# Rotation sums moved to VectorE at each group's first unit, in an attention kernel with a routed feed-forward block

**Profile.** One profiled execution on the slowest core, in us unless ns is written; L12 is line 12 of the kernel. 1 busy time (PEld: TensorE's weight loads), 2 busy tenths in 40 slices (PEclk: granted clock), 3 DMA queues, 4 the chain that ended last, 5 costly groups with the idle time before them and its releaser, 6 DMA issues.

```text
span 1140.9 us, 21240 instructions
## 1 busy us (share of the span) xinstructions
PE 1058.2 (93%) x6960; PEld 667.2 (58%) x6960; DVE 814.3 (71%) x1982; ACT 559.5 (49%) x821; POOL 786.1 (69%) x445
## 2 busy tenths in 40 slices
PE   3989997798999899989999999989998999899997
PEld 3889995445656455655564556555655565555453
DVE  7999988668666766676667666776677767767533
ACT  4645544554454445444544454445444544445544
POOL 3456635677777667776777677767776777678764
PEclk9999999799999899999999999999999999899999
DMA  5553226242124212421242124212422241212100
GB/s 197 171 163 104 101 91 187 66 112 57 38 57 130 75 39 56 130 74 38 56 130 74 38 56 129 57 55 56 111 65 66 56 111 56 74 38 56 39 2 19
DMA packets 61830, 92.05 MB, mean 81 GB/s; under 512 B 23234, under 2 KB 41028, under 8 KB 61260
## 3 DMA queue, kind: packets, MB, share of 16 engines
q1 hardware_dynamic: 61772, 91.37, 28.3%
HBM read 47.57 MB, written 16.78 MB: 56 GB/s over the span
## 4 chain that ended last, share of the span: by engine, by line
PE 65%; DVE 7%; issue 4%; ACT 3%; POOL 2%; DMA 1%; SPq 1%; DVEq 0%; ACTq 0%; POOLq 0%
PE a_bank_s L1375 17%; PE a_bank_o L1398 17%; PE a_bank_f L1298 9%; PE a_bank_f L110 7%; PE a_bank_d L1411 5%; PE a_bank_m L1344 5%; PE a_bank_s L1385 5%; DVE a_scanned L1158 3%; PE a_bank_f L1286 2%; DVE kept_work L1128 2%; ACT kept_qs L1080 1%; DVE kept_work L1122 1%; PE a_bank_d L1353 1%; DVE a_qsin L1123 1%; DMA kept_xT<-scratch_xt 1%
## 5 line engine op out<-in xcount | busy, mean ns | idle before, releaser
L1158 DVE CUSTOM_DVE_ANT_0 a_scanned<-a_bank_m,a_alibi 128x512 bf16<-128x512 f32 x502 | 326.2, 687 | 237.2 <-PE a_bank_m L1344 234.9
L1080 ACT ACTIVATE kept_qs<-a_bank_s 128x1024 f32<-128x1024 f32 x256 | 262.2, 1024 | 325.6 <-PE a_bank_s L1385 302.8
L970 POOL TENSOR_TENSOR a_psum<-a_psum,kept_qs 128x1024 f32<-128x1024 f32 x126 | 301.2, 2390 | 16.2 <-ACT kept_qs L1080 9.4
L966 POOL TENSOR_TENSOR a_psum<-kept_qs 128x1024 f32<-128x1024 f32 x64 | 153.2, 2393 | 212.2 <-ACT kept_qs L1080 107.4
L1375 PE MATMUL a_bank_s<-a_q,a_k 64*128 64x512 f32 x1536 | 244.3, 423 | 22.6 <-ACT kept_qs L1080 21.5
L1398 PE MATMUL a_bank_o<-kept_qs,a_v 128*64 128x512 f32 x1024 | 255.8, 615 | 1.5 <-ACT kept_outs L1034 1.3
L1375 PEld LDWEIGHTS a_bank_s<-a_q,a_k 64*128 64x128 f32 x1536 | 128.8, 186 | 146.4 <-issue 66.5
L1398 PEld LDWEIGHTS a_bank_o<-kept_qs,a_v 128*64 128x64 f32 x1024 | 63.9, 138 | 123.7 <-issue 110.5
L1344 PE MATMUL a_bank_m<-a_k,a_q 64*128 64x512 f32 x502 | 103.1, 405 | 6.3 <-DVE a_mx L1158 5.7
L1385 PE MATMUL a_bank_s<-a_qrow,a_krow 64*128 64x512 f32 x512 | 102.3, 395 | 0.0
L955 POOL TENSOR_TENSOR a_ol<-kept_outs,a_oh 128x512 fp32r<-128x512 f32 x64 | 82.8, 1294 | 14.8 <-ACT a_oh L1051 14.6
(11 more groups left out here) (201 smaller groups left out, 1762.3 us busy)
## 6 DMA issues: line engine op xcount, KB each, us to landing
a_alibi<-in_alibi SPq DMA_DIRECT2D x32, 512.0 KB, 3.9
kept_work<-a_qsin SPq DMA_DIRECT2D x124, 128.0 KB, 2.3
kept_xT<-scratch_xt SPq DMA_DIRECT2D x16, 512.0 KB, 5.7
kept_xT<-scratch_xt SPq DMA_DIRECT2D x32, 256.0 KB, 6.3
kept_qs<-in_x SPq DMA_DIRECT2D x8, 512.0 KB, 4.1
scratch_xt<-kept_outs SPq DMA_DIRECT2D x8, 512.0 KB, 4.6
scratch_xt<-xTl SPq DMA_DIRECT2D x8, 512.0 KB, 5.3
scratch_res<-kept_acc SPq DMA_DIRECT2D x8, 512.0 KB, 3.2
```

Of the source, the lines that this page charges most:

```text
L966: pool.tensor_tensor(psum[:], p[:, 0], p[:, 1], ALU.add).then_inc(psum_done, 1)
L970: pool.tensor_tensor(psum[:], psum[:], p[:, kt], ALU.add).then_inc(psum_done, 1)
L1080: act.activation(p[:, kt], bank_s[:], ACT.Exp).then_inc(exp_done, 1)
L1158: dve.tensor_tensor_reduce(out=scanned[:, j], in0=bank[:, j], in1=alibi[:, g % 2, i // TT, j], scale=1.0, scalar=LOWEST, op0=ALU.add, op1= ...
```

**Starting point.**

| what | before |
|---|---|
| timed runs, median | 1146.71 us |
| profiled execution | 1142.72 us |
| its span in the profile | 1140.9 us |
| mean granted clock of TensorE | 0.979 |
| TensorE matmul (PE) busy | 1058.2 us, 93% |
| VectorE (DVE) busy | 814.3 us, 71% |
| GpSimd (POOL) busy | 786.1 us, 69% |
| ScalarE (ACT) busy | 559.5 us, 49% |

**Reference program.**

```
xn = layernorm(x)
# attention: 16 query heads, 4 key/value heads, head size 64
q, k, v = xn @ Wq, xn @ Wk, xn @ Wv
q = q * cos + rotate_half(q) * sin          # the same for k
attn = softmax(q @ k.T / 8 + slope[head] * (key_pos - query_pos))
a = (attn @ v) @ Wo
# routed block: the 256 tokens of highest score in each sequence
top, idx = top_k(xn @ w_router, 256)
y = gelu(xn[idx] @ W1 + b1) @ W2 + b2
f = xn.at[idx].add(sigmoid(top) * y)
out = x + a + f
```

**Patch.** Both sums of queries, and the second sum of keys, are issued by VectorE in unit 0 of a group, after that unit's maxima; GpSimd issues none. ScalarE's copies of the queries come in units 1 and 2 in every group. In the third group both query halves are turned in unit 5. Before the batches: the queries of group 1 are projected and turned ahead of the first maxima, their sums come after the first `negate`, ScalarE issues the two transfers of the low maxima rows of group 0, and GpSimd clears `krow` only when VectorE's first three copies are done.

```diff
--- before.py
+++ after.py
@@ -856,7 +856,8 @@
 
         def place_max(f, g):
 
-            for row, src, ready in ((ROW_MAX, nmh, neg_hi), (ROW_MAX + 1, nml, neg_lo)):
+            rows = ((ROW_MAX, nmh, neg_hi), (ROW_MAX + 1, nml, neg_lo))
+            for row, src, ready in rows[:1] if isinstance(f, int) and f == 0 else rows:
                 sp.wait_ge(ready, f + 1)
                 for j in range(2):
                     at = j * HD + row
@@ -923,6 +924,7 @@
     @block.gpsimd
     def _(pool):
         pool.memset(mx[:], 0.0).then_inc(mem_set, 1)
+        pool.wait_ge(hi_set, 3)
         pool.memset(krow[:].bitcast(F32), 0.0).then_inc(mem_set, 1)
         for g in range(KV):
             pool.memset(qrow[:, g].bitcast(F32), 0.0).then_inc(mem_set, 1)
@@ -938,17 +940,6 @@
             pool.wait_ge(k_hi, 2 * b + n + 1)
             pool.tensor_tensor(k[:, 2 + n], kcos[:, n], k[:, n].bitcast(F32),
                                ALU.subtract).then_inc(k_lo, 1)
-
-        def sum_queries(f, n):
-            pool.wait_ge(swap_in, SWAP_IN * (f + 1))
-            pool.wait_ge(q_mul, 4 * (f + 1))
-            pool.wait_ge(q_sum, 2 * f + n)
-            pool.tensor_tensor(straight[:, n], straight[:, n], swapped[:, n], ALU.subtract).then_inc(q_sum, 1)
-
-        def sum_keys(b, n):
-            pool.wait_ge(kswap_in, SWAP_IN * (b + 1))
-            pool.wait_ge(k_sum, 2 * b + n)
-            pool.tensor_tensor(kcos[:, n], kcos[:, n], kswapped[:, n], ALU.subtract).then_inc(k_sum, 1)
 
         def output_lo(r, half, slot):
             pool.wait_ge(oh_done, r + 1)
@@ -978,11 +969,7 @@
             for g in range(KV):
                 s = 4 * b + g
                 for u in range(UNITS):
-                    if u == (3 if g >= 2 else 2) and rotates(b, g):
-                        sum_queries(s + 2, 1)
-                    if u == 2 and g == 3 and not is_last(b):
-                        sum_keys(b + 1, 1)
-                    if u == (3 if g >= 2 else 2) and rotates(b, g):
+                    if u == 2 and rotates(b, g):
                         lo_queries(s + 2, (g + 2) % KV, 0)
                     if u == 4 and rotates(b, g):
                         lo_queries(s + 2, (g + 2) % KV, 1)
@@ -1050,6 +1037,14 @@
                 act.wait_ge(wo_mm, 2 * TT * b)
             act.activation(oh[:, slot], o[:, half], ACT.Copy).then_inc(oh_done, 1)
 
+        def place_low_max(f, g):
+            act.wait_ge(rows_set, 4)
+            act.wait_ge(neg_lo, f + 1)
+            for j in range(2):
+                at = j * HD + ROW_MAX + 1
+                act.dma_start(qrow[at:at + 1, g].rearrange("o m (t c) -> o (m t) c", c=P).bitcast(F32),
+                              nml[j * 2 * TT:(j + 1) * 2 * TT, :].bitcast(F32)).then_inc(max_in, 16)
+
         act.wait_ge(kept.keyrows_in, 2 * 16)
         act.wait_ge(kept.slopes_in, 2 * 16)
         act.wait_ge(mem_set, 3)
@@ -1058,6 +1053,7 @@
             act.activation(*slope_rows(j, 0), ACT.Copy).then_inc(rows_set, 1)
         for half in range(2):
             values(0, half, (bank_o, bank_d)[half])
+        place_low_max(0, 0)
         for n in range(2):
             queries_hi(1, 1, n)
         act.wait_ge(w_in, 16)
@@ -1084,13 +1080,13 @@
                         keys_hi(b + 1, 0)
                     if u == 0 and g == 0 and past(b, 1):
                         keys_hi(b, 1)
-                    if u == (2 if g >= 2 else 1) and rotates(b, g):
+                    if u == 1 and rotates(b, g):
                         queries_hi(s + 2, (g + 2) % KV, 0)
                     if u == 2 and (past(b, 1) or g > 0):
                         invert(2 * s - 1)
                     if u == (3 if g == 2 else 2) and (past(b, 1) or g > 0):
                         output_hi(2 * s - 2, 0, (2 * g - 2) % OT, *before)
-                    if u == 3 and rotates(b, g):
+                    if u == 2 and rotates(b, g):
                         queries_hi(s + 2, (g + 2) % KV, 1)
                     if u == 4 and (past(b, 1) or g > 0):
                         output_hi(2 * s - 1, 1, (2 * g - 1) % OT, *before)
@@ -1194,15 +1190,13 @@
             dve.tensor_tensor(acc[:, t], bank[:, 0:D], acc[:, t], ALU.add).then_inc(acc_done, 1)
 
         dve.wait_ge(mem_set, 1)
+        for n in range(2):
+            turn_queries(1, n)
         for i in range(UNITS):
-            if i == 2:
-                for n in range(2):
-                    turn_queries(1, n)
-            if i == UNITS - 1:
-                for n in range(2):
-                    sum_queries(1, n)
             maxima(0, 0, i, FIRST[i % 2])
         negate(0)
+        for n in range(2):
+            sum_queries(1, n)
         for i in range(UNITS - AHEAD):
             maxima(0, 1, i, FIRST[i % 2])
         for n in range(2):
@@ -1226,22 +1220,24 @@
                         add_part(g, 1)
                     if (m := max_unit(b, g, u)):
                         maxima(*m)
+                    if u == 0 and g == 3 and not is_last(b):
+                        sum_keys(b + 1, 1)
+                    if u == 0 and rotates(b, g):
+                        for n in range(2):
+                            sum_queries(s + 2, n)
                     if u in (0, 1) and g == 2 and not is_last(b):
                         turn_keys(b + 1, u)
                     if u in (0, 1) and g % 2 == 1:
                         add_part(g, u + 2)
                     if u == 6 and g % 2 == 0:
                         add_part(g, 0)
-                    n = u - (0, 0, 2, 1)[g]
-                    if n == 0 and rotates(b, g):
-                        sum_queries(s + 2, 0)
                     if u == 3 and (past(b, 1) or g > 0):
                         normalize(2 * s - 1, 1)
                     if u == 4 and g == 2 and not is_last(b):
                         sum_keys(b + 1, 0)
-                    n = u - (5 if g == 2 else 4)
-                    if n in (0, 1) and projects(b, g):
-                        turn_queries(s + 3, n)
+                    for n in range(2):
+                        if u == (5 if g == 2 else 4 + n) and projects(b, g):
+                            turn_queries(s + 3, n)
                     if u == 7:
                         normalize(2 * s, 0)
 
@@ -1411,15 +1407,11 @@
                 last = pe.matmul(bank_d[j * HD:(j + 1) * HD], ones[:], psum[:, j], start=True, stop=True)
             last.then_inc(den_mm, 1)
 
-        queries(1, 0)
+        queries(1)
         for i in range(UNITS):
             maxima(0, 0, i, FIRST[i % 2], 1)
-            if i == 1:
-                queries(1, 1)
-            if i == 2:
-                values(0, bank_o)
-            if i == 3:
-                values(1, bank_d)
+            if i in (1, 2):
+                values(i - 1, (bank_o, bank_d)[i - 1])
         after_values(0, 1)
         transpose_maxima(0, 0)
         for i in range(UNITS - AHEAD):
```

**Predicted.** TensorE was taken to bound the kernel where the change acts. The terms -21 - 11 + 3 + 2.5 gave -26 us; with a little taken off, 1123 us was predicted, between 1113 and 1138 us, with chance 0.88 for faster.

**Outcome.** Run time went down by 2.4%.

The changed kernel takes 1120.04 us (median of 4 runs, 1118.46 to 1121.89) against 1147.53 us (4 runs); the ratio is 0.976, with a 95% interval of 0.973 to 0.979. The profiled execution took 1118.46 us with a span of 1116.7 us, 24.2 us less than the span before. The mean granted clock of TensorE rose from 0.979 to 0.988.

A forecast was written before the change was run, and what follows sets the result against it.

The forecast's parts named there:

- one stall per batch: Third group of seven batches: VectorE's sum of queries, slowed beside a GpSimd addition, delays ScalarE's exponential; TensorE waits up to 3.0 us.
- 21 us for the waits: Third group of seven batches: moving the sum two units earlier removes TensorE's waits for exponentials, 7 x 3.0 = 21 us.
- 11 us for the clock: Matrix products after each stall run slow, about 1.6 us each time; 11 us gained if the lower clock comes from the stall.
- 2.5 us for the start of attention: Prologue: ScalarE issues two transfers and waits for later sums, so its copies of the slopes end some 2.5 us later.
- About 3 us for ScalarE's fuller unit: First group of a batch: ScalarE's second copy in an already full unit costs about 0.4 us each, 3 us in all.
- The relief of GpSimd: GpSimd loses 38 sums of 1.3 us, VectorE gets them at 0.7 us; neither bounds a batch, so no gain was counted.
- The way to the slower side: VectorE's sums heaped in first units meet GpSimd's additions, 2.8 us each, delaying row maxima: 1152 us; chance of slower 0.05.

**Why the prediction was right, and which terms were off.**

- **The main cause was foreseen and is shown.** The prediction named one stall per batch, and it is the main cause of the gain: in the third group VectorE's sum of queries starts 0.1 us after a GpSimd addition and takes 2.84 us instead of 0.69 us, ScalarE waits in front of its copy, the next exponential is late, and TensorE waits 2.97 us. Moving that one sum two units earlier in the kernel before, and nothing else, gave 1123.9 us against 1150.8 us (ratio 0.980), and putting the third group's slots back in the changed kernel gave 1150.8 us (ratio 1.002 to the kernel before). When GpSimd's addition waited for the sum in the old slot, the sum took 0.69 us and TensorE's wait fell to 0.83 us: it is the collision, not the lateness. The Trainium skill, page "SBUF — State Buffer", section "Who interferes with whom", says that a VectorE instruction with two SBUF inputs contends with a GpSimd instruction that reads SBUF, and that the ports they share are an exclusive lock. The trace agrees: held sums ended 0.55 us after the GpSimd instruction beside them, where a free sum takes 0.69 us, and the maxima, which read one operand from PSUM, took 0.68 us beside a running addition.
- **21 us for the waits was right.** The prediction took seven waits of 3.0 us. TensorE's wait for exponentials fell from 21.5 to 5.1 us. Both traces have a mark that recurs once a batch, with six periods between the first and the last. In the two periods that ran at full clock before, the gain is 3.17 us each, and six such make 19.0 us of the 25.9 us gained between the marks; the seventh stall (2.74 us) lay in the first batch.
- **11 us for the clock was too much: 6.9 us.** The prediction took the 1.6 us seen behind one stall and multiplied it by seven. The stall is the same 2.97 us in every period, but two of the six were at a granted clock of 1.00 and paid nothing, the others paid 1.1, 1.2, 2.2 and 2.4 us; the period of the stall that was read paid 1.1 us as a whole. After the change, with no such stall, all six show 1.00, and so do all six with the slot alone moved and with GpSimd made to wait, where 0.83 us of the stall is left; with the slot put back four of six are lowered again. That the clock's loss hangs on the stall is borne out, its size in a given batch is not predictable from the one that was read. The granted clock averaged 0.72 in the 6 us behind the stall at 511 us, so TensorE was at its lower level of 1.2 GHz for part of them, and 1.00, the level of 2.4 GHz, in the 6 us behind the one at 745 us.
- **2.5 us for the start of attention was too little: 4.1 us.** The prediction summed the issue of two transfers by ScalarE and the later sums. ScalarE's first exponential moved from 209.80 to 213.93 us. ScalarE was held 1.91 us by issuing two transfers, and its copies waited 1.4 us of that (with SyncE issuing them the gap from sum to copy was 0.71 us instead of 2.13 us). The other 2.7 us or so is the sums, which began at 202.49 instead of 199.69 us because they stand behind the maxima and the negation. Part of it came with the clock: the projections now ahead of the first maxima ran at a granted clock of 0.72 (as in the kernel before, where VectorE did not wait for them). In the single execution with SyncE issuing they ran at 1.00, and the first exponential came 27.1 us after ScalarE's table load, against 29.9 us in the changed kernel and 26.0 us before. With the 1.4 us of the issue added that is 28.5 us, so by this estimate the start costs 2.5 us at the higher clock, as forecast, and some 1.5 us are the clock's. The chain of maxima that this shortened ended only 0.9 us earlier, at 201.96 us against 202.83 us for the first negation.
- **About 3 us for ScalarE's fuller unit was too much.** The prediction put 0.4 us on a second copy in a unit that was already full. With the copy brought forward in the first group of a batch, TensorE waited 0.24 to 0.27 us in each of six batches. That is 1.6 us. Against it stands a gain that was not foreseen: the output projection in unit 7 of the third group had waited 0.35 us for the second half of the turned queries (2.6 us in 8 times, the last shorter); that wait is gone, since the third group turns both halves in unit 5.
- **The relief of GpSimd was said to be worth nothing, and it may be worth a little, once the slot is right.** The change takes 37 sums off GpSimd, not the 38 of the prediction. With the slot alone moved a period is 113.6 us, with the whole change 112.7 us; of the 0.9 us between them 0.35 us is the wait of the output projection, less the 0.27 us of the fuller unit, and the largest part is a wait for the keys. With the slot alone, VectorE's sum of keys took 1.82 us beside a GpSimd addition that GpSimd's own sum had pushed back, and TensorE waited 0.74 us for what followed; with the whole change it took 1.05 us and that wait is gone. That GpSimd's own sum is what pushed the addition is read from the order of the rows; it was not run by itself.
- **The way to the slower side did not come.** The prediction feared that the sums heaped on VectorE in a group's first unit would meet GpSimd's additions there. All 62 sums of queries on VectorE take 0.68 to 0.69 us after the change (0.68 to 2.84 us before, for 32): the last addition has ended when they start. Seven of those before, in the fourth group, had been held as well (1.88 to 2.03 us), and TensorE did not wait for an exponential behind them.

Against the sum as it was forecast, -26.5 us before rounding, the clock was off by +4.1 us, the start by +1.6 us, the fuller unit by -1.4 us and the unforeseen wait by -2.6 us, with +0.4 us for the stalls: -24.4 us, and the spans show -24.2 us. 1123 us was forecast and 1120.0 us measured. That the sum came out so near is in part luck, since terms that were off by up to 4.1 us cancelled. Nor do the spans tell all: the medians lie 27.5 us apart. The profiled execution of the kernel before, 1142.72 us at a mean clock of 0.979, was faster than its timed ones; 13 later ones took 1144.92 to 1155.66 us at mean clocks of 0.969 to 0.979. So in most executions the clock probably cost more than the 6.9 us read here, nearer the 11 us of the forecast; this is not shown.

**What to carry to other kernels.**

When one group of instructions has a mean far above its median (VectorE's 32 sums here: 1.44 us against 0.69 us), look at the longest one beside the other engines' timeline: a VectorE operation with both inputs in SBUF that starts just after a long GpSimd one reading SBUF ended, in these traces, only after it, and the engine that stands behind it in program order carries the delay to the bottleneck. Such an operation belongs where GpSimd has nothing pending; moving it two units gave 2% here, and taking work off GpSimd while leaving that operation in its slot gave nothing (1150.75 us against 1150.84 us). A stall of the bottleneck of 3 us cost between nothing and 2.4 us more in the clock here, so price that by the mean over several stalls, not by the one looked at first.

**What was not expected of the hardware.**

- Two transfers issued by ScalarE held it for 1.91 us (0.95 us each); SyncE's two from the same tile took 1.31 us in the kernel before. Why is open.
- VectorE's copies from SBUF to SBUF are slower beside GpSimd too. At the start of attention VectorE's first copy took 1.91 us beside GpSimd's clearing of memory, and 0.56 us when GpSimd was made to wait. The profiled execution gained nothing by it, because VectorE's next work waited for the projections and started at 188.76 us (188.74 us before); in the single execution whose projections ran at the higher clock it started at 186.37 us, so there the earlier end of the copies can have helped. The page of the Trainium skill named above, in the same section, counts copies and casts among the operations that can take the shared ports.
- Stalls of the same 2.97 us were followed by a lowered granted clock in some batches (0.72 over the next 6 us) and by none in others (1.00).
